# A pre-norm attention and ternary feed-forward layer on one core: fp32 weighing in the first and last group, ternary weights and the last addition moved

## The chip, the cores and the metric

One core of a Trainium2 chip. The metric is the device time of the kernel in microseconds, the median of three runs. TensorE (PE) multiplies, VectorE (DVE), ScalarE (ACT) and GpSimd (POOL) do the elementwise work, SyncE (SP) issues the loads and stores.

## The reference

x is 8 groups of 512 tokens of 128 features, fp32.

```python
def layer(x, W, b, w_up, w_down):
    n = layernorm(x)
    q, k, v = split(einsum('bsd,fd->bsf', n, W) + b, 3)
    attn = einsum('bik,bjk->bij', q, k) / 128
    attn = softmax(attn, axis=1)              # over the queries
    x = x + einsum('bij,bjk->bik', attn, v)
    h = gelu(ternary_linear(layernorm(x), w_up))    # exact gelu, 512 wide
    return x + ternary_linear(h, w_down)

def ternary_linear(x, w):
    alpha = mean(abs(w))
    w_t = sign(w) * (abs(w) > 0.5 * alpha)
    x_norm = x / (sqrt(mean(x * x, -1)) + 1e-8)
    return x_norm @ w_t.T
```

## The kernel before

The work goes in 16 steps. Steps 0 to 7 (up to A_END) are the attention of one group each, steps 8 to 15 (up to B_END) the feed-forward of one group each. A group is 4 tiles of 128 tokens. Each engine has its own program, written out by hand, and semaphores join them; an engine works through its program in order, so the order of the calls is the schedule.

Precision comes from splits: an fp32 matrix is held as an fp16 head and an fp16 rest, and a product is three fp16 matmuls (head by head, head by rest, rest by head). ACT makes the heads (x_head, kq_head, p_head, v_head, h_head), DVE the rests (x_rest, kq_rest, v_rest, h_rest), POOL the rest of the probabilities (p_rest).

The path of a group n: DVE token_stats(n) and combine_stats(n); POOL roots(n); apply_norm(n) in four tiles on POOL, or on DVE where dve_tiles(n) says so; PE transposes(n) into psT; ACT x_head(n); DVE x_rest(n). For attention then PE project_keys(n) (keys folded with queries), ACT kq_head, DVE kq_rest; PE scores(s) into the four banks psS[0..3], project_values(s) into psV; DVE maximum and exp_bias; ACT exp(s, j), one for each bank. The softmax's divisor goes into the values: DVE divide_values(s) waits for all four exps. ACT makes p_head(s, 0..2) and v_head(s), POOL p_rest(s, 0..2), DVE v_rest(s). weigh_values(s) on PE is, for each of four output tiles, nine fp16 matmuls over three key tiles and one fp32 matmul over the fourth, which isn't split (prob32). Each is 128x128 by 128 columns. DVE add_attention(s) adds the result into x and so frees psO and lets token_stats(s + 8) run.

The weighing of s runs in PE's step s + 1, behind project_values; transposes(s + 2) are queued behind it. For the last attention group it runs in step 9: after project_up(9), ahead of sum_squares(8) and project_down(8); add_attention(7) on DVE stands in step 9 ahead of h_rest(9, 0).

Feed-forward: project_up(s) (two fp16 matmuls of 512 columns into each of psS[0..3]), gelu in place on ACT, h_head and h_rest, sum_squares(s) and project_down(s) on PE with 32 fp16 matmuls of 128 columns each, mean_square(s) on DVE, root_meansq(s) on POOL, rms_reciprocal(s) and add_ffn(s) on DVE, and the store. sum_squares(s - 1), project_down(s - 1), mean_square(s - 1) and add_ffn(s - 1) run in step s. The ternary weights are made by POOL compare_below(0..1), DVE ternary(0..1) and POOL halve_ternary, all in the first two steps. keep_warm are matmuls on ones that nothing reads.

Buffers: prob holds three tiles in one copy, so exp(s, j) waits for p_rest(s - 1, j); prob32, p_hi, p_lo, v_s, v_hi and v_lo have two copies.

Of the kernel before, what the change touches and what calls it, by code (L numbers as in the profile page):

```python
# [28 lines left out]
P = 128  # L29
# [21 lines left out]
def build(nc, x_d, w_d, bcol_d, wup_d, wdn_d, out_d):  # L51
# [12 lines left out]
    with ExitStack() as ctx:  # L64
# [54 lines left out]
        prob = sb("prob", [P, P_SPLIT, TOKENS])  # L119
        prob32 = sb("prob32", [P, 2, TOKENS])  # L120
# [104 lines left out]
        def dve_tiles(n):  # L225

            if n == 0:
                return range(0, 2)
            if n == 1:
                return range(0, TILES)  # L230
            if n == A_END - 1:
                return range(0, TILES)
            return range(0, TILES) if n == A_END + 2 else range(0)
# [35 lines left out]
        def _(act):  # L269
# [40 lines left out]
            def exp(s, j):  # L310
                act.wait_ge(bias_ready, 2 * s + j // 2 + 1)
                if s >= 1 and j < P_SPLIT:
                    act.wait_ge(plo_pool, P_SPLIT * (s - 1) + j + 1)
                    if j == 0:
                        act.wait_ge(rsum_ready, s)
                out = prob[:, j, :] if j < P_SPLIT else prob32[:, s % 2, :]
                nc.scalar.activation(out, psS[j][:, :], ACT.Exp, bias=nbias[:, j:j + 1],  # L317
                                     scale=scl[:, EXP_SCALE:EXP_SCALE + 1],
                                     accum_out=psums[:, j:j + 1]).then_inc(exp_done, 1)

            def p_head(s, j):
                act.wait_ge(exp_done, 4 * s + j + 1)
                nc.scalar.copy(p_hi[:, s % 2, j, :], prob[:, j, :]).then_inc(phi_ready, 1)  # L323
# [24 lines left out]
            for s in range(A_END):  # L348
                if s == 0:
                    exp(0, 0)  # L350
                if s + 1 < A_END:
                    kq_head(s + 1)
                for j in range(1 if s == 0 else 0, TILES):
                    exp(s, j)
                for j in range(P_SPLIT):
                    p_head(s, j)
                x_head(s + 2)
                v_head(s)
            for s in range(A_END, B_END):
                if A_END < s < B_END - 1:  # L360
# [5 lines left out]
                h_head(s, 1)  # L366
                gelu(s, 3)
# [4 lines left out]
        def _(pool):  # L372
# [35 lines left out]
            def p_rest(s, j):  # L408
                pool.wait_ge(phi_ready, P_SPLIT * s + j + 1)
                nc.gpsimd.tensor_tensor(p_lo[:, s % 2, j, :], prob[:, j, :], p_hi[:, s % 2, j, :],  # L410
# [22 lines left out]
            roots(1)  # L433
            pool.wait_ge(thresholds_ready, 1)
            compare_below(0)
            compare_below(1)
            roots(2)
            apply_norm(2)
            for s in range(A_END):
                if s >= 1:  # L440
                    for j in range(P_SPLIT):
                        p_rest(s - 1, j)
# [6 lines left out]
                if s == 1:  # L449
                    halve_ternary()  # L450
            for j in range(P_SPLIT):
                p_rest(A_END - 1, j)
# [10 lines left out]
        def _(dve):  # L463
# [79 lines left out]
            def v_rest(s):  # L543
                dve.wait_ge(vhi_ready, s + 1)
# [43 lines left out]
            def add_ffn(s):  # L588
# [4 lines left out]
                for t in range(TILES):  # L593
# [57 lines left out]
                                           in1=wv_hi[:, :], op0=ALU.mult, op1=ALU.subtract).then_inc(wv_split, 1)  # L651
            apply_norm(1)
            kq_rest(0)
            token_stats(2)
            combine_stats(2)

            x_rest(1)
            for s in range(A_END):
# [15 lines left out]
                if s > 0:  # L674
                    combine_stats(s + 3)
                if s + 2 == A_END - 1:
                    apply_norm(s + 2)
                elif s > 0:
                    token_stats(s + 4)
                if s + 1 < A_END:  # L680
                    kq_rest(s + 1)
                if s == 0:
                    token_stats(s + 3)
                    combine_stats(s + 3)
                    token_stats(s + 4)
                    ternary(0)
                    ternary(1)
                if s + 2 == A_END - 1:
# [13 lines left out]
            for s in range(A_END + 1, B_END):  # L702
                if s + 1 < B_END:
# [3 lines left out]
                if s == A_END + 1:  # L707
                    add_attention(A_END - 1)
# [16 lines left out]
        def _(pe):  # L725
# [48 lines left out]
            def weigh_values(s):  # L774
                pe.wait_ge(vlo_ready, s + 1)
                pe.wait_ge(plo_pool, P_SPLIT * (s + 1))
# [4 lines left out]
                for t in range(TILES):  # L781
# [6 lines left out]
                    last = nc.tensor.matmul(psO[:, t, :], prob32[:, u, t * P:(t + 1) * P], v_s[:, u, P_SPLIT, :],  # L788
                                            start=False, stop=True)
                last.then_inc(pv_done, 1)  # L790

# [27 lines left out]
            def project_down(s):  # L819
                g = s - A_END  # L820
                if g < 2:
                    pe.wait_ge(vs_ready if g == 0 else x2_ready, GROUPS)
# [34 lines left out]
            for s in range(A_END):  # L857
# [6 lines left out]
                if s >= 1:  # L864
# [15 lines left out]
            sum_squares(B_END - 1)  # L880
# [29 lines left out]
```

## Time and profile before

| what | value |
|---|---|
| median of 3 runs | 141.78 us (141.54 to 141.92) |
| profiled execution, its own time | 140.96 us |
| span of its trace | 139.2 us |
| busy share: PE, DVE, ACT, POOL | 86%, 86%, 66%, 66% |
| mean granted TensorE clock | 0.975 |

The span is from the first to the last recorded work of the profiled execution. Times in the trace count from the span's start. A busy PE is not PE at its peak, since matmuls overlap; the spacing of their starts tells their price.

### The profile page before, as it was taken

To read this page: it belongs to the slowest core of one execution; us is meant where nothing else is said; L and a number is where in the kernel's file an instruction comes from. 1 tells how busy PE (TensorE), PEld (TensorE's weight loads), DVE (VectorE), ACT (ScalarE), POOL (GpSimd) and SP (SyncE) were. 2 spreads that over 40 slices of the span, in tenths; PEclk is the share of its full clock that TensorE was granted. 3 is DMA by queue.
4 is the path that set the end of the run, shared out by engine and by line. 5 is a ranking of instruction groups with operands and counts; after the bars stand their busy time and mean duration, and the time that the engine had idled before them with its cause. 6 is when DMAs were issued, how large, how long until landed. Compare 5 with 4: busy or idle time off the path is not lost.

```text
span 139.2 us, 3469 instructions
## 1 busy us (share of the span) xinstructions
PE 120.0 (86%) x1233; PEld 87.6 (63%) x1233; DVE 119.8 (86%) x421; ACT 91.2 (66%) x195; POOL 92.5 (66%) x149
## 2 busy tenths in 40 slices
PE   5895981999999999999979549999898989999770
PEld 1242540767869495956849224997876869788660
DVE  2998999989989898999987898089999999998933
ACT  3273295695959597885939999508494949669100
POOL 2459729889797998798898943417768698430330
PEclk9999999999999999999999965899999999999999
DMA  4990000000000000000000000000202102021022
GB/s 141 302 365 3 2 0 0 5 0 0 7 0 2 0 5 0 0 2 5 0 0 0 0 0 5 0 0 5 78 7 75 44 32 80 0 82 75 0 80 75
DMA packets 2897, 5.14 MB, mean 37 GB/s; under 512 B 448, under 2 KB 576, under 8 KB 2880
## 3 DMA queue, kind: packets, MB, share of 16 engines
q1 hardware_dynamic: 2736, 4.92, 9.9%
q8 instruction: 10, 0.16, 0.5%
q14 instruction: 7, 0.06, 0.1%
q10 hardware_dynamic: 144, 0.00, 0.1%
HBM read 2.82 MB, written 2.10 MB: 35 GB/s over the span
## 4 chain that ended last, share of the span: by engine, by line
DVE 42%; ACT 22%; issue 15%; POOL 9%; PE 7%; DMA 2%; DVEq 0%; POOLq 0%; ACTq 0%
ACT prob L317 11%; DVE psQ L525 9%; ACT p_hi L323 7%; DVE bn L470 5%; DVE xT_lo L501 5%; POOL rms L425 4%; DVE h_lo L567 4%; DVE x L594 3%; DVE xn L495 2%; DVE v_lo L545 2%; DMA x<-in_x 2%; POOL xn L404 2%; DVE mv L483 2%; DVE on_diag L578 2%; DVE tern L513 2%
## 5 line engine op out<-in xcount | busy, mean ns | idle before, releaser
L410 POOL TENSOR_TENSOR p_lo<-prob,p_hi 128x512 f16<-128x512 f32 x24 | 27.9, 1190 | 4.8 <-ACT p_hi L323 4.8
L317 ACT ACTIVATE prob<-psS,nbias,scl 128x512 f32<-128x512 f32 x32 | 24.5, 775 | 5.6 <-DVE nbias L530 5.6
L404 POOL TENSOR_SCALAR xn<-x,nmean,rstd 128x128 f32<-128x128 f32 x50 | 22.1, 455 | 8.4 <-DVE rstd L560 7.4
L567 DVE SCALAR_TENSOR_TENSOR h_lo<-h_hi,psS 128x512 f16<-128x512 f16 x32 | 20.7, 679 | 0.7 <-ACT h_hi L339 0.5
L525 DVE TENSOR_REDUCE psQ<-psS 128x1 f32<-128x512 f32 x32 | 20.6, 688 | 0.0
L785 PE MATMUL psO<-v_hi,p_hi 128*128 128x128 f16 x96 | 18.3, 223 | 1.1 <-DVE v_lo L545 1.0
L425 POOL TENSOR_TENSOR rms<-meansq,p_half 128x4 f32<-128x4 f32 x8 | 8.1, 1006 | 16.3 <-DVE on_diag L578 16.3
L332 ACT ACTIVATE psS<-psS 128x512 f32<-128x512 f32 x32 | 17.8, 599 | 1.4 <-PE psS L802 1.4
L786 PE MATMUL psO<-v_lo,p_hi 128*128 128x128 f16 x96 | 18.1, 222 | 0.0
L787 PE MATMUL psO<-v_hi,p_lo 128*128 128x128 f16 x96 | 18.1, 222 | 0.0
L339 ACT ACTIVATE h_hi<-psS 128x512 f16<-128x512 f32 x32 | 17.7, 623 | 0.0
L740 PE MATMUL psT<-ident,xn 128*128 128x128 f32 x64 | 10.8, 293 | 7.0 <-DVE xn L495 4.5
L815 PE MATMUL psQ<-h_hi 128*128 128x128 f16 x128 | 15.2, 219 | 1.0 <-DVE h_lo L567 1.0
L470 DVE BATCH_NORM_STATS2 bn<-x 128x6 f32<-128x128 f32 x64 | 13.7, 276 | 2.0 <-DMA x<-in_x 2.0
L816 PE MATMUL psQ<-h_lo,h_hi 128*128 128x128 f16 x128 | 15.2, 219 | 0.0
L788 PE MATMUL psO<-v_s,prob 128*128 128x128 f32 x64 | 14.4, 307 | 0.0
L815 PEld LDWEIGHTS psQ<-h_hi 128*128 128x128 f16 x128 | 12.5, 98 | 1.9 <-DVE h_lo L567 1.2
L392 POOL TENSOR_TENSOR root<-mv,p_half 128x8 f32<-128x8 f32 x8 | 13.1, 1636 | 0.7
L801 PE MATMUL psS<-xT_hi,tern 128*128 128x512 f16 x32 | 13.1, 409 | 0.5 <-DVE h_lo L567 0.5
L740 PEld LDWEIGHTS psT<-ident,xn 128*128 128x128 f32 x64 | 7.1, 145 | 10.1 <-DVE xn L495 5.5
L323 ACT CAST p_hi<-prob 128x512 f16<-128x512 f32 x24 | 13.3, 629 | 0.0
L501 DVE SCALAR_TENSOR_TENSOR xT_lo<-psT,xT_hi 128x512 f16<-128x512 f32 x16 | 10.9, 682 | 2.6 <-ACT xT_hi L302 1.8
(119 smaller groups left out, 342.0 us busy)
## 6 DMA issues: line engine op xcount, KB each, us to landing
x<-in_x SPq DMA_DIRECT2D x8, 256.0 KB, 5.1
out<-x SPq DMA_DIRECT2D x8, 256.0 KB, 2.0
ffn_w<-in_w_up_t SPq DMA_DIRECT2D x1, 256.0 KB, 4.4
ffn_w<-in_w_down_t SPq DMA_DIRECT2D x1, 256.0 KB, 4.6
w_nat<-in_w SPq DMA_DIRECT2D x1, 192.0 KB, 2.9
b_col<-in_b_cols ACTq DMA_DIRECT2D x1, 1.5 KB, 3.1
```

The source lines that it names most:

```text
L317: nc.scalar.activation(out, psS[j][:, :], ACT.Exp, bias=nbias[:, j:j + 1], scale=scl[:, EXP_SCALE:EXP_SCALE + 1], accum_out=psums[:, j:j + ...
L323: nc.scalar.copy(p_hi[:, s % 2, j, :], prob[:, j, :]).then_inc(phi_ready, 1)
L404: last = nc.gpsimd.tensor_scalar(xn[:, u, t * D:(t + 1) * D], x[:, n % GROUPS, t * D:(t + 1) * D], nmean[:, u, t:t + 1], rstd[:, u, t:t + ...
L410: nc.gpsimd.tensor_tensor(p_lo[:, s % 2, j, :], prob[:, j, :], p_hi[:, s % 2, j, :], ALU.subtract).then_inc(plo_pool, 1)
L470: last = nc.vector.bn_stats(bn[:, n % 2, t, :], x[:, n % GROUPS, t * D:(t + 1) * D])
L525: nc.vector.tensor_reduce(nmax[:, j:j + 1], psS[j][:, :], AX.X, ALU.max, negate=True).then_inc(max_done, 1)
L567: nc.vector.scalar_tensor_tensor(out=h_lo[:, s % 2, c, :], in0=h_hi[:, s % 2, c, :], scalar=-1.0 / S_H, in1=psS[c][:, :], op0=ALU.mult, op ...
L740: last = nc.tensor.transpose(psT[:, t * P:(t + 1) * P], xn[:, n % 2, t * D:(t + 1) * D], ident[:, :])
L785: nc.tensor.matmul(psO[:, t, :], hi, v_hi[:, u, j, :], start=(j == 0), stop=False)
L786: nc.tensor.matmul(psO[:, t, :], hi, v_lo[:, u, j, :], start=False, stop=False)
L787: nc.tensor.matmul(psO[:, t, :], lo, v_hi[:, u, j, :], start=False, stop=False)
L815: nc.tensor.matmul(out, hi, hi, start=(c == 0), stop=False)
```

## The change

In words: the weighing of groups 0 and 7 is done by weigh_whole, which multiplies the fp32 probabilities (all four key tiles) by the fp32 values, 16 matmuls of 128 columns, with no p_head, v_head, p_rest and v_rest for these two groups. prob becomes four tiles in two copies; exp(s, 0) waits for the weighing of s - 2 in place of p_rest. weigh_whole(7) is cut in two: output tiles 0 and 1 between project_up(8) and project_up(9), tiles 2 and 3 behind project_down(8); transposes(10) go behind project_up(9). ternary(0) moves to DVE's step 7, ternary(1) behind step 7, halve_ternary behind apply_norm(10) on POOL, and PE waits for them where it uses them. apply_norm(1) is shared by DVE and POOL, apply_norm(10) goes from DVE to POOL. compare_below(1), token_stats, combine_stats, x_rest(1), x_rest(10), x_head(10) and add_attention(7) change places.

```diff
@@ buffers and shares
-        prob = sb("prob", [P, P_SPLIT, TOKENS])
-        prob32 = sb("prob32", [P, 2, TOKENS])
+        prob = sb("prob", [P, 2, TILES, TOKENS])
@@ dve_tiles(n)
             if n == 1:
-                return range(0, TILES)
-            if n == A_END - 1:
-                return range(0, TILES)
-            return range(0, TILES) if n == A_END + 2 else range(0)
+                return range(0, 2)
+            return range(0, TILES) if n == A_END - 1 else range(0)
+        def splits(s):
+            return max(0, min(s, A_END - 2))
@@ ACT
             def exp(s, j):
                 act.wait_ge(bias_ready, 2 * s + j // 2 + 1)
-                if s >= 1 and j < P_SPLIT:
-                    act.wait_ge(plo_pool, P_SPLIT * (s - 1) + j + 1)
-                    if j == 0:
+                if j == 0:
+                    if s >= 1:
                         act.wait_ge(rsum_ready, s)
+                    if s >= 2:
+                        act.wait_ge(pv_done, s - 1)
@@ ACT, step s < A_END
-                for j in range(P_SPLIT):
-                    p_head(s, j)
+                if 0 < s < A_END - 1:
+                    for j in range(P_SPLIT):
+                        p_head(s, j)
                 x_head(s + 2)
-                v_head(s)
+                if 0 < s < A_END - 1:
+                    v_head(s)
             for s in range(A_END, B_END):
-                if A_END < s < B_END - 1:
+                if A_END + 1 < s < B_END - 1:
                     x_head(s + 1)
...
                 h_head(s, 1)
+                if s == A_END + 1:
+                    x_head(s + 1)
@@ POOL
             roots(1)
+            apply_norm(1)
             pool.wait_ge(thresholds_ready, 1)
             compare_below(0)
-            compare_below(1)
             roots(2)
             apply_norm(2)
+            compare_below(1)
...
-                    for j in range(P_SPLIT):
-                        p_rest(s - 1, j)
+                    if s >= 2:
+                        for j in range(P_SPLIT):
+                            p_rest(s - 1, j)
...
-                if s == 1:
-                    halve_ternary()
-            for j in range(P_SPLIT):
-                p_rest(A_END - 1, j)
+            apply_norm(A_END + 2)
+            halve_ternary()
             roots(A_END + 3)
@@ DVE
+            token_stats(2)
             apply_norm(1)
             kq_rest(0)
-            token_stats(2)
             combine_stats(2)
-            x_rest(1)
...
                 maximum(s, 0)
+                if s == 0:
+                    x_rest(1)
                 maximum(s, 1)
...
-                if s >= 1:
+                if s >= 2:
                     v_rest(s - 1)
...
-                if s > 0:
+                if s == A_END - 1:
+                    ternary(0)
+                if s > 3:
                     combine_stats(s + 3)
                 if s + 2 == A_END - 1:
                     apply_norm(s + 2)
+                elif s > 3:
+                    token_stats(s + 4)
                 elif s > 0:
-                    token_stats(s + 4)
+                    token_stats(s + 3)
                 if s + 1 < A_END:
                     kq_rest(s + 1)
                 if s == 0:
                     token_stats(s + 3)
+                if s <= 3:
                     combine_stats(s + 3)
-                    token_stats(s + 4)
-                    ternary(0)
-                    ternary(1)
-                if s + 2 == A_END - 1:
+                if s == 3 or s + 2 == A_END - 1:
                     token_stats(s + 4)
...
             norm_reciprocal(A_END + 2)
-            apply_norm(A_END + 2)
-            v_rest(A_END - 1)
             combine_stats(A_END + 3)
+            ternary(1)
...
-                if s + 1 < B_END:
+                if s > A_END + 1 and s + 1 < B_END:
                     x_rest(s + 1)
...
-                if s == A_END + 1:
-                    add_attention(A_END - 1)
                 h_rest(s, 0)
                 mean_square(s - 1)
                 h_rest(s, 1)
                 h_rest(s, 2)
+                if s == A_END + 1:
+                    x_rest(s + 1)
...
+                if s == A_END + 1:
+                    add_attention(A_END - 1)
                 rms_reciprocal(s - 1)
@@ PE
+            def weigh_whole(s, tiles):
+                pe.wait_ge(exp_done, TILES * (s + 1))
+                pe.wait_ge(vs_ready, s + 1)
+                if s >= 1:
+                    pe.wait_ge(x2_ready, s)
+                for t in tiles:
+                    for j in range(TILES):
+                        p = prob[:, s % 2, j, t * P:(t + 1) * P]
+                        last = nc.tensor.matmul(psO[:, t, :], p, v_s[:, s % 2, j, :], start=(j == 0),
+                                                stop=(j == TILES - 1))
+                if TILES - 1 in tiles:
+                    last.then_inc(pv_done, 1)
...
-                if s >= 1:
+                if s == 1:
+                    weigh_whole(0, range(TILES))
+                elif s > 1:
                     weigh_values(s - 1)
                 if s + 2 <= A_END:
                     transposes(s + 2)
-            pe.wait_ge(tern_ready, 2)
-            pe.wait_ge(half_ready, 1)
             transposes(A_END + 1)
+            pe.wait_ge(tern_ready, 1)
             project_up(A_END)
+            weigh_whole(A_END - 1, range(0, 2))
             for s in range(A_END + 1, B_END):
-                if s + 1 < B_END:
+                if s > A_END + 1 and s + 1 < B_END:
                     transposes(s + 1)
                 project_up(s)
                 if s == A_END + 1:
-                    weigh_values(A_END - 1)
+                    transposes(s + 1)
                 sum_squares(s - 1)
+                if s == A_END + 1:
+                    pe.wait_ge(tern_ready, 2)
+                    pe.wait_ge(half_ready, 1)
                 project_down(s - 1)
+                if s == A_END + 1:
+                    weigh_whole(A_END - 1, range(2, TILES))
```

## Rows read from the trace of the kernel before

**Rows 1.** The page's granted TensorE clock, tenths, 40 equal slices of the span

```profile
PEclk9999999999999999999999965899999999999999
```

**Rows 2.** Timeline of DVE, one attention step: start, us, line, operation, idle before

```profile
31.22 0.69 DVE L501 SCALAR_TENSOR_TENSOR xT_lo<-psT,xT_hi 128x512 f16<-128x512 f32 x1 [0.44 <-ACT xT_hi L302]
...
36.96 0.75 DVE L550 SCALAR_TENSOR_TENSOR x<-psO,scl,x 128x512 f32<-128x512 f32 x1 [0.17 <-PE psO L788]
...
38.96 0.69 DVE L501 SCALAR_TENSOR_TENSOR xT_lo<-psT,xT_hi 128x512 f16<-128x512 f32 x1 [0.44 <-ACT xT_hi L302]
```

**Rows 3.** Timeline of DVE, steps 0 and 1

```profile
10.86 1.68 DVE L495 TENSOR_SCALAR xn<-x,nmean,rstd 128x128 f32<-128x128 f32 x4 [0.46 <-POOL rstd L389]
...
19.71 0.84 DVE L470 BATCH_NORM_STATS2 bn<-x 128x6 f32<-128x128 f32 x4
20.47 2.29 DVE L513 SCALAR_TENSOR_TENSOR tern<-ffn_w,scl,t_lt 128x512 f16<-128x512 f32 x2
...
23.49 0.68 DVE L501 SCALAR_TENSOR_TENSOR xT_lo<-psT,xT_hi 128x512 f16<-128x512 f32 x1
```

**Rows 4.** Timeline of ACT, steps 0 and 1

```profile
16.46 0.78 ACT L317 ACTIVATE prob<-psS,nbias,scl 128x512 f32<-128x512 f32 x1 [2.58 <-DVE nbias L530]
...
19.96 1.67 ACT L323 CAST p_hi<-prob 128x512 f16<-128x512 f32 x3
...
25.09 0.60 ACT L308 ACTIVATE kq_hi<-psT 128x512 f16<-128x512 f32 x1 [0.97 <-PE psT L749]
26.00 0.78 ACT L317 ACTIVATE prob<-psS,nbias,scl 128x512 f32<-128x512 f32 x1 [0.32 <-DVE nbias L530]
```

**Rows 5.** Timeline of PE, step 1, and one pair of step 9

```profile
24.23 0.39 PE L747 MATMUL psT<-xT_hi,m_hi 128*128 128x512 f16 x1 [2.87 <-DVE xT_lo L501]
...
25.89 0.23 PE L785 MATMUL psO<-v_hi,p_hi 128*128 128x128 f16 x1 [0.17 <-DVE v_lo L545]
...
27.96 0.44 PE L788 MATMUL psO<-v_s,prob 128*128 128x128 f32 x2
28.24 0.22 PE L785 MATMUL psO<-v_hi,p_hi 128*128 128x128 f16 x1
...
28.74 0.44 PE L788 MATMUL psO<-v_s,prob 128*128 128x128 f32 x2
29.20 0.63 PE L740 MATMUL psT<-ident,xn 128*128 128x128 f32 x4
...
87.34 0.74 PE L788 MATMUL psO<-v_s,prob 128*128 128x128 f32 x2
```

**Rows 6.** A stretch: length, then busy us of each engine, clock, DMA

```profile
81.50:82.00 0.50, 0.50 (x3) 0.50 (x4) 0.50 (x5) 0.50 (x3) 0.00 (x0) 0.50 0.00 0
```

**Rows 7.** Timelines of PE, ACT and DVE, steps 7 to 10

```profile
76.19 0.60 PE L740 MATMUL psT<-ident,xn 128*128 128x128 f32 x4
...
77.76 0.61 ACT L304 ACTIVATE xT_hi<-psT 128x512 f16<-128x512 f32 x1
...
78.25 0.52 ACT L327 CAST v_hi<-v_s 128x384 f16<-128x384 f32 x1
...
79.41 1.94 DVE L495 TENSOR_SCALAR xn<-x,nmean,rstd 128x128 f32<-128x128 f32 x4
...
80.08 1.56 ACT L332 ACTIVATE psS<-psS 128x512 f32<-128x512 f32 x3
...
81.40 1.12 PE L740 MATMUL psT<-ident,xn 128*128 128x128 f32 x4 [2.88 <-DVE xn L495]
...
83.66 1.28 DVE L567 SCALAR_TENSOR_TENSOR h_lo<-h_hi,psS 128x512 f16<-128x512 f16 x2 [0.20 <-ACT h_hi L339]
...
90.48 0.75 DVE L550 SCALAR_TENSOR_TENSOR x<-psO,scl,x 128x512 f32<-128x512 f32 x1 [3.88 <-PE psO L788]
...
92.26 0.29 DVE L578 SCALAR_TENSOR_TENSOR on_diag<-psQ,ident 128x128 f32<-128x128 f32 x1 [0.44 <-PE psQ L816]
...
97.19 0.68 DVE L501 SCALAR_TENSOR_TENSOR xT_lo<-psT,xT_hi 128x512 f16<-128x512 f32 x1
```

More of the change, by code:

```diff
@@ L311, in exp @@
                 act.wait_ge(bias_ready, 2 * s + j // 2 + 1)
-                if s >= 1 and j < P_SPLIT:
-                    act.wait_ge(plo_pool, P_SPLIT * (s - 1) + j + 1)
-                    if j == 0:
+                if j == 0:
+                    if s >= 1:
                         act.wait_ge(rsum_ready, s)
-                out = prob[:, j, :] if j < P_SPLIT else prob32[:, s % 2, :]
-                nc.scalar.activation(out, psS[j][:, :], ACT.Exp, bias=nbias[:, j:j + 1],
+                    if s >= 2:
+                        act.wait_ge(pv_done, s - 1)
+                nc.scalar.activation(prob[:, s % 2, j, :], psS[j][:, :], ACT.Exp, bias=nbias[:, j:j + 1],
                                      scale=scl[:, EXP_SCALE:EXP_SCALE + 1],
@@ L322, in p_head @@
                 act.wait_ge(exp_done, 4 * s + j + 1)
-                nc.scalar.copy(p_hi[:, s % 2, j, :], prob[:, j, :]).then_inc(phi_ready, 1)
+                nc.scalar.copy(p_hi[:, s % 2, j, :], prob[:, s % 2, j, :]).then_inc(phi_ready, 1)
             def v_head(s):
@@ L408, in p_rest @@
             def p_rest(s, j):
-                pool.wait_ge(phi_ready, P_SPLIT * s + j + 1)
-                nc.gpsimd.tensor_tensor(p_lo[:, s % 2, j, :], prob[:, j, :], p_hi[:, s % 2, j, :],
+                pool.wait_ge(phi_ready, P_SPLIT * splits(s - 1) + j + 1)
+                nc.gpsimd.tensor_tensor(p_lo[:, s % 2, j, :], prob[:, s % 2, j, :], p_hi[:, s % 2, j, :],
                                         ALU.subtract).then_inc(plo_pool, 1)
@@ L543, in v_rest @@
             def v_rest(s):
-                dve.wait_ge(vhi_ready, s + 1)
+                dve.wait_ge(vhi_ready, splits(s))
                 nc.vector.tensor_tensor(v_lo[:, s % 2, :, :], v_s[:, s % 2, 0:P_SPLIT, :], v_hi[:, s % 2, :, :],
@@ L774, in weigh_values @@
             def weigh_values(s):
-                pe.wait_ge(vlo_ready, s + 1)
-                pe.wait_ge(plo_pool, P_SPLIT * (s + 1))
+                pe.wait_ge(vlo_ready, splits(s))
+                pe.wait_ge(plo_pool, P_SPLIT * splits(s))
                 pe.wait_ge(exp_done, TILES * (s + 1))
@@ L787, in weigh_values @@
                         nc.tensor.matmul(psO[:, t, :], lo, v_hi[:, u, j, :], start=False, stop=False)
-                    last = nc.tensor.matmul(psO[:, t, :], prob32[:, u, t * P:(t + 1) * P], v_s[:, u, P_SPLIT, :],
+                    last = nc.tensor.matmul(psO[:, t, :], prob[:, u, P_SPLIT, t * P:(t + 1) * P], v_s[:, u, P_SPLIT, :],
                                             start=False, stop=True)
                 last.then_inc(pv_done, 1)
+            def weigh_whole(s, tiles):
[10 more added lines that the diff above has]
+                    last.then_inc(pv_done, 1)
             def project_up(s):
@@ L820, in project_down @@
                 g = s - A_END
-                if g < 2:
-                    pe.wait_ge(vs_ready if g == 0 else x2_ready, GROUPS)
+                if g == 0:
+                    pe.wait_ge(vs_ready, GROUPS)
+                elif g == 1:
+                    pe.wait_ge(x2_ready, GROUPS)
                 else:
```

## The prediction

> **What bounds the kernel now.** I read the clock line of the profile page first [rows 1]: TensorE holds its full clock in every slice but three just behind the middle, so one stretch is special. Then the chain of waits and the timelines of one steady attention step [rows 2]. A step is a loop over engines: x_rest(s+1) on DVE, two maxima and exp_bias, four exps and three p_heads on ACT (1.67 us for the three [rows 4]), x_head, and x_rest again. It starts at 31.22 and again at 38.96, so its period is 7.74 us, and DVE waits 0.17 us for the weighing and 0.44 us for x_head in it: 0.61 us of slack. PE is not what it waits for. In the second half DVE sets the pace without pauses. So I look for what the change takes out of three places: the start up to the second step's exps, the weighing of group 0, and the passage from attention to feed-forward.
>
> **The start (steps 0 and 1).** I follow the new order with the old durations.
> 1. apply_norm(1) was four DVE tiles, from 10.86, 1.68 us [rows 3]. Now DVE does two (0.84) and POOL two. token_stats(2) goes into the 0.46 us pause ahead of them, so the tiles start near 11.1 and end near 11.95, 0.6 earlier than 12.54. kq_rest(0) takes 0.6, to 12.55. Before the first maximum DVE no longer does token_stats(2) and x_rest(1); it waits for the first three score matmuls (0.22 each and 0.17 of draining, to 13.4). Then maximum, x_rest(1), maximum, 0.6 each, and exp_bias with its hand-over, 0.3: first exp at 15.56 for 16.46 [rows 4], 0.90 earlier. POOL's compare_below(1) moves behind apply_norm(2), so xn(2) is early enough for a transpose 0.9 earlier.
> 2. ACT: the three p_heads of step 0 (1.66) and its v_head go, so x_head(2) stands where they began, 19.96 less 0.90: 19.06.
> 3. DVE: token_stats(4) (0.84) and both ternaries (2.29 together) no longer stand between combine_stats(3) and divide_values(0) [rows 3]. DVE now waits for exp(0,3) and its sum, about 19.2; the reciprocal takes 0.2, v_s 19.45 to 20.05, then x_rest(2) at 20.05 for 23.49: 3.44 earlier. project_keys(2) started 0.74 behind it (24.23 [rows 5]), now 20.79, kq_head 0.86 later (25.09 [rows 4]) with 0.49 until the next one can start: exp(1,0) at 22.14. It was 26.00; 3.86 earlier.
> 4. Now the price. weigh_values(0) is 36 fp16 matmuls and 4 fp32 ones; weigh_whole(0) is 16 fp32 ones. Nine fp16 take 28.24 to 28.74, 0.056 each; an fp32 one, shown as two records, 27.96 to 28.24, 0.28 [rows 5]. Before: 36 x 0.056 + 4 x 0.28 = 3.12. Now 16 x 0.28 = 4.45, which I take. No fp32 ones stand back to back in this trace; the lower bound is the 0.22 that remains if a change of type costs one fp16 slot: 3.5. The upper bound is the half-clock record pair, 0.74 against 0.44, so 0.58 each.
> 5. keys and values of step 1 take 24.23 to 25.89 less 0.17 idle and 0.17 of draining: 1.32 [rows 5]. So weigh_whole(0) runs 22.11 to 26.56. transposes(3) is queued behind it, and scores(2), project_keys(3), kq_head(3) and exp(2,0) behind that. They started from 29.20; now 26.56, **2.64 earlier**. DVE's add_attention(0) waits for it too, with divide_values(1) and x_rest(3) behind (36.96 to 38.96 less 0.44 is 1.56 [rows 2]), so x_rest(3) at about 28.2 for 31.22; at exp(2,0) PE's path is the later one. ACT alone would have given 3.86; the weighing gives back 1.2.
>
> The Trainium skill (FP8 and Floating Point Precision, TensorE Precision Notes) has true fp32 as four passes through the array. The trace shows 0.28, which is five fp16 slots, where that rule would make it four, 0.22; by the rule step 5's weighing would be 3.6 and the gain there about 3.5. Either way it speaks against the change: three fp16 matmuls (0.17) become one fp32.
>
> **Steps 2 to 6.** The loop of [rows 2] is kept. The new wait of exp(s,0) for the weighing of s-2 is met by some 4 us: add_attention(1), behind that weighing, is at 36.96, and exp(3,0) comes some 2.5 (23.49 to 26.00) after 38.96. The wait for p_lo goes, but p_lo was not last. combine_stats moves behind kq_rest; POOL needs it a step later, so nothing. token_stats lost in step 0 returns in step 3 as a second one: 0.84 and a gap of 0.05 against a slack of 0.61, so 0.25 lost. First half: 2.64 - 0.25 = **2.4 earlier**.
>
> **The middle**, in the old trace's clock time, from [rows 7].
> 1. ternary(0) comes into DVE's step 7. It costs 1.15 while POOL is busy, maybe 0.7 while it idles. add_attention(6) had a pause ahead of it, so at most 0.4 is pushed. DVE isn't last there.
> 2. ACT: x_head(9) started at 77.76, held by the p_heads. These are gone; now it waits for transposes(9), 76.19 + 0.60: start 76.84, so 0.92 earlier. v_head (0.52) is gone too. gelu(8,0), after the table load, at 78.65 for 80.08: **1.43 earlier**.
> 3. DVE had apply_norm(10) (1.94) and v_rest there; POOL, free of three p_rest, takes the norm (its 1.8 from about 79.2, so xn(10) stays near 81.0) and then halves tern (0.6). DVE does ternary(1), 1.15, and is at h_rest(8,0) before ACT's h_head is. The last two h_rests ran 83.66 to 84.94; now to 83.5.
> 4. PE: project_up(8) ends as before, 76.19 + 0.45 of transposes + 8 x 0.22, near 78.4. Now two tiles of weigh_whole(7), 2.2 us, to 80.6. The 2.88 us pause before the 81.40 transposes shrinks to one under 1 us. The old trace has the granted clock at 0.50 (1.2 GHz) in 81.5 to 82.0 [rows 6], behind that pause, and at full (2.4 GHz) again from the slice after 87 [rows 1]. A pause as long stands before 24.23 [rows 5] and the clock held in its slice [rows 1]. With less than 1 us I take it to hold; the rival is below. project_up(9) follows h_rest(8,c), its last pair 83.5 to 83.95; transposes(10) to 84.4; sum_squares(8), 32 x 0.056 = 1.78, to 86.18; mean_square(8) at 86.35. It was at 92.26, since weigh_values(7) and half clock lay before it: **5.9 earlier**.
> 5. DVE from mean_square(8) to x_rest(11): 92.26 to 97.19, 4.93. Now x_rest(10) (0.6) and add_attention(7) (0.66, so far in the shade of a 3.88 wait at 90.48) come into this stretch: 6.2, and 0.1 for gaps. x_rest(11) at 92.65 for 97.19: **4.5 earlier**. PE meanwhile: project_down(8) 1.78, two more tiles 2.2, to 90.16; add_attention(7) is due at about 90.75, so 0.4 us to spare.
>
> From x_rest(11) on the code is the old one and DVE is full; all later work moves along. The stores, a smaller load, move too.
>
> **Sum.** 2.4 + 4.5 = 6.9. The profiled execution took 140.96 us with a span of 139.2; so span 132.3, time 134.1. The median of the runs is 141.78, 0.82 above the profiled one, so I predict **134.9 us**, 4.9% less. What a measurement here can't tell from no change is 0.3%, 0.4 us.
>
> **The rivals.**
> - *fp32 matmuls back to back take 0.22* (place: step 5 of the start). ACT then sets that step: 3.86 instead of 2.64, so 1.2 more: 133.7. For: each pass alone would be two fp16 slots. Against: the only spacing shown is 0.28. Chance 0.13.
> - *The clock still falls in the middle.* For: PE between 80.6 and 84 has work for some 60% of the time only. Against: a 0.8 us pause in every step so far did no harm. If it is at half from 81.5, project_up's last pair loses 0.43, the transposes 0.45, sum_squares up to 1.78; with recovery inside the latter 2.1 in all. Time 137.0. Chance 0.11.
> - *The start gives less* (a wait I don't see takes the first 1 to 2 us back: x of group 2 not landed by 10.3, POOL late with xn(2) or xn(3), contention of POOL and DVE). For: two ternaries cost 2.29 under POOL's load, POOL gets more work early. Against: ACT, not POOL, is last there. About 136.4. Chance 0.14.
> - *Slower than before*: one mechanism, the price W of one fp32 matmul in a row of them. The first half loses 16 x (W - 0.28), the middle as much less some 1.4 of shade (0.9 of PE idle, 0.4 before add_attention). 6.9 + 1.4 = 32 x (W - 0.28) gives W = 0.54 as the point where it decides; at the half-clock bound of 0.58 the time is 143.1. For: 0.58 has a row. Against: it needs half clock in both weighings. Chance 0.02.
> - *Forecast as it stands* (134.0 to 135.8): chance 0.60.
>
> **Numbers.** The likeliest is 134.9. The range goes from the fast fp32 case, 133.5, to past the clock case, 137.4, leaving out about 1 in 10 above. Faster by over 0.3%: all but the last case and a rest, 0.97; within 0.3%: 0.01; slower: 0.02.
>
> **What would show it.** First exp near 15.6; x_rest(2) near 20; a DVE line free of ternaries there; transposes(3) near 26.6, behind 16 fp32 matmuls of 4.45; period 7.74 kept; gelu(8,0) about 3.8 before 80.08; clock at full in all slices after the middle; x_rest(11) near 90.3. The prediction is wrong if fp32 matmuls are spaced otherwise than 0.28, if a slice behind the middle has a lower clock, or if a new wait appears at exp(s,0) for the weighing.

## The result and the profile after

The changed kernel takes 132.94 us in the median (132.70 to 134.24, four runs) and the kernel before 141.66 us on the same chip; the ratio is 0.941 [0.934, 0.949]. The forecast was 134.9 us with a range from 133.5: the direction is right, and the gain is 8.7 us where 6.9 were forecast.

The profiled execution took 132.70 us with a span of 130.9 us, 8.3 us less than before. The page of the changed kernel, span, busy shares and granted clock:

```profile
span 130.9 us, 3391 instructions
...
PE 117.5 (90%) x1209; PEld 87.4 (67%) x1209; DVE 114.9 (88%) x413; ACT 87.5 (67%) x187; POOL 87.9 (67%) x149
...
PEclk9999999999999999999999999999999999999997
```

The three slices of low clock behind the middle [rows 1] are gone.

**Start.** ACT, then DVE, then PE of the changed kernel. Each row is start, duration, engine, line, operation; a bracket is the idle time before it and what ended it.

```profile
15.40 0.78 ACT L318 ACTIVATE prob<-psS,nbias,scl 128x512 f32<-128x512 f32 x1 [2.24 <-DVE nbias L535]
...
22.06 0.78 ACT L318 ACTIVATE prob<-psS,nbias,scl 128x512 f32<-128x512 f32 x1
...
29.95 0.77 ACT L318 ACTIVATE prob<-psS,nbias,scl 128x512 f32<-128x512 f32 x1
```

```profile
19.89 0.68 DVE L506 SCALAR_TENSOR_TENSOR xT_lo<-psT,xT_hi 128x512 f16<-128x512 f32 x1
...
25.78 0.75 DVE L555 SCALAR_TENSOR_TENSOR x<-psO,scl,x 128x512 f32<-128x512 f32 x1 [0.64 <-PE psO L810]
...
27.29 0.69 DVE L506 SCALAR_TENSOR_TENSOR xT_lo<-psT,xT_hi 128x512 f16<-128x512 f32 x1
```

```profile
20.62 0.39 PE L756 MATMUL psT<-xT_hi,m_hi 128*128 128x512 f16 x1 [0.32 <-DVE xT_lo L506]
...
21.95 3.79 PE L810 MATMUL psO<-v_s,prob 128*128 128x128 f32 x32
25.58 0.60 PE L749 MATMUL psT<-ident,xn 128*128 128x128 f32 x4
```

The first exp is at 15.40 (forecast 15.56), x_rest(2) at 19.89 (20.05), exp(1,0) at 22.06 (22.14). The weighing of group 0 is one row of 32 records, two for each matmul. The transposes start 3.63 us behind it, so one fp32 matmul in a row costs 0.227 us; the forecast had 0.28 and 4.45 us. transposes(3) are 3.62 us earlier than in [rows 5], not 2.64, and exp(2,0) is 3.78 us earlier (33.73 in the trace of before).

**Step 3**, with its second token_stats, on DVE of the changed kernel:

```profile
39.80 0.67 DVE L524 SCALAR_TENSOR_TENSOR kq_lo<-psT,kq_hi 128x512 f16<-128x512 f32 x1
40.39 0.37 DVE L488 BATCH_NORM_AGGREGATE mv<-bn 128x2 f32<-128x6 f32 x4
40.67 0.84 DVE L475 BATCH_NORM_STATS2 bn<-x 128x6 f32<-128x128 f32 x4
41.43 0.73 DVE L555 SCALAR_TENSOR_TENSOR x<-psO,scl,x 128x512 f32<-128x512 f32 x1
...
42.28 0.69 DVE L543 SCALAR_TENSOR_TENSOR v_s<-psV,rsums 128x512 f32<-128x512 f32 x1
42.90 0.69 DVE L506 SCALAR_TENSOR_TENSOR xT_lo<-psT,xT_hi 128x512 f16<-128x512 f32 x1
```

Both waits of [rows 2], 0.17 and 0.44 us, are gone, and x_rest(5) comes 7.74 us behind x_rest(4) (35.16), which is the old period. The step absorbed it whole.

**Middle.** PE, ACT and DVE of the changed kernel, steps 7 to 10:

```profile
74.57 1.95 PE L810 MATMUL psO<-v_s,prob 128*128 128x128 f32 x16
77.89 0.38 PE L824 MATMUL psS<-xT_hi,tern 128*128 128x512 f16 x1 [1.37 <-DVE h_lo L572]
...
80.32 0.60 PE L749 MATMUL psT<-ident,xn 128*128 128x128 f32 x4
...
84.33 2.00 PE L810 MATMUL psO<-v_s,prob 128*128 128x128 f32 x16
```

```profile
69.39 0.78 ACT L318 ACTIVATE prob<-psS,nbias,scl 128x512 f32<-128x512 f32 x1 [2.41 <-DVE nbias L535]
...
74.95 1.56 ACT L333 ACTIVATE psS<-psS 128x512 f32<-128x512 f32 x3
```

```profile
75.24 0.72 DVE L518 SCALAR_TENSOR_TENSOR tern<-ffn_w,scl,t_lt 128x512 f16<-128x512 f32 x1
77.05 1.28 DVE L572 SCALAR_TENSOR_TENSOR h_lo<-h_hi,psS 128x512 f16<-128x512 f16 x2 [1.09 <-ACT h_hi L340]
...
82.74 0.29 DVE L583 SCALAR_TENSOR_TENSOR on_diag<-psQ,ident 128x128 f32<-128x128 f32 x1 [1.01 <-PE psQ L839]
...
87.03 0.73 DVE L555 SCALAR_TENSOR_TENSOR x<-psO,scl,x 128x512 f32<-128x512 f32 x1
...
88.93 0.68 DVE L506 SCALAR_TENSOR_TENSOR xT_lo<-psT,xT_hi 128x512 f16<-128x512 f32 x1
```

Against [rows 7], with the 3.79 us that exp(7,0) is early (69.39 for 73.18) taken off: gelu(8,0) comes 1.34 us earlier (forecast 1.43), mean_square(8) 5.73 (forecast 5.9), x_rest(11) 4.47 (forecast 4.5). add_attention(7) waits for nothing, where it had waited 3.88 us. PE's pause is 1.37 us, more than the "under 1" of the forecast (the half ahead of it takes 1.8 us, not 2.2), and the clock held. From x_rest(11), 8.26 us earlier, the rest moves along.

### The profile page after: what moved, and what is told of

It is laid out like the page before. It is cut to its first block, busy times and chain, and to the rows that moved or that the text cites. A ratio compares the mean times of both kernels' runs of the same rounds, so it can differ in the third digit from the quotient of the medians.

```text
span 130.9 us, 3391 instructions
## 1 busy us (share of the span) xinstructions
PE 117.5 (90%) x1209; PEld 87.4 (67%) x1209; DVE 114.9 (88%) x413; ACT 87.5 (67%) x187; POOL 87.9 (67%) x149
## 4 chain that ended last, share of the span: by engine, by line
DVE 39%; ACT 19%; issue 14%; PE 13%; POOL 10%; DMA 2%; DVEq 0%; POOLq 0%
ACT prob L318 10%; DVE psQ L530 7%; DVE xT_lo L506 5%; DVE bn L475 5%; DVE h_lo L572 4%; POOL rms L430 4%; ACT p_hi L324 4%; DVE x L599 3%; PE psO L810 3%; POOL xn L409 3%; DMA x<-in_x 2%; DVE mv L488 2%; DVE v_lo L550 2%; DVE on_diag L583 2%; DVE v_s L543 2%
## 5 line engine op out<-in xcount | busy, mean ns | idle before, releaser
L409 POOL TENSOR_SCALAR xn<-x,nmean,rstd 128x128 f32<-128x128 f32 x56 | 25.3, 464 | 8.7 <-DVE rstd L565 6.8
L415 POOL TENSOR_TENSOR p_lo<-prob,p_hi 128x512 f16<-128x512 f32 x18 | 20.3, 1157 | 5.3 <-ACT p_hi L324 5.3
L794 PE MATMUL psO<-v_hi,p_hi 128*128 128x128 f16 x72 | 13.3, 220 | 0.9 <-DVE v_lo L550 0.8
L824 PE MATMUL psS<-xT_hi,tern 128*128 128x512 f16 x32 | 12.2, 380 | 1.7 <-DVE h_lo L572 1.7
L795 PE MATMUL psO<-v_lo,p_hi 128*128 128x128 f16 x72 | 13.3, 219 | 0.0
L796 PE MATMUL psO<-v_hi,p_lo 128*128 128x128 f16 x72 | 13.3, 219 | 0.0
L839 PEld LDWEIGHTS psQ<-h_lo,h_hi 128*128 128x128 f16 x128 | 12.5, 98 | 0.7
L778 PE MATMUL psS<-xT_hi,kq_hi 128*128 128x512 f16 x32 | 12.1, 379 | 0.0
L779 PE MATMUL psS<-xT_lo,kq_hi 128*128 128x512 f16 x32 | 12.1, 379 | 0.0
L780 PE MATMUL psS<-xT_hi,kq_lo 128*128 128x512 f16 x32 | 12.1, 379 | 0.0
```

The source lines that it names most:

```text
L409: last = nc.gpsimd.tensor_scalar(xn[:, u, t * D:(t + 1) * D], x[:, n % GROUPS, t * D:(t + 1) * D], nmean[:, u, t:t + 1], rstd[:, u, t:t + ...
L415: nc.gpsimd.tensor_tensor(p_lo[:, s % 2, j, :], prob[:, s % 2, j, :], p_hi[:, s % 2, j, :], ALU.subtract).then_inc(plo_pool, 1)
L794: nc.tensor.matmul(psO[:, t, :], hi, v_hi[:, u, j, :], start=(j == 0), stop=False)
L839: last = nc.tensor.matmul(out, hi, lo, start=False, stop=(c == FC - 1))
```

## The experiments

Theory A, in the expectations, is what the trace of after had suggested: an fp32 matmul in a row costs four fp16 slots, and PE's pauses decide the clock. Each gives its rivals. Times are medians; the kernel before ran beside each set at 140.83, 140.92 and 141.70 us.

### What an fp32 matmul costs

**before_fp32_paired**: the kernel before, with each odd output tile beginning with its fp32 matmul, so that two stand side by side.

```diff
                 for t in range(TILES):
+                    if t % 2 == 1:
+                        nc.tensor.matmul(psO[:, t, :], prob32[...], v_s[...], start=True, stop=False)
                     for j in range(P_SPLIT):
...
+                    if t % 2 == 0:
                         last = nc.tensor.matmul(psO[:, t, :], prob32[...], v_s[...], start=False, stop=True)
```

> The kernel before; in each weighing the fp32 matmul of the output tiles 1 and 3 is put ahead of their nine fp16 ones, so two fp32 matmuls stand together, twice, instead of four alone. Theory A: an fp32 matmul costs 0.222 us (four fp16 slots) and a change of type costs one slot more (0.055), so a pair takes 0.50 where two alone took 0.56, and a weighing takes 3.0 instead of 3.12. Theory B (the forecast's): each costs 0.28 wherever it stands, pair 0.56, weighing 3.12. The time of the kernel moves by under 0.5 us under both; the spacing in the trace decides.

Measured: 140.85 us, ratio 0.995 [0.990, 0.999], about half a per cent less and at most one. PE in its trace, a pair between fp16 matmuls:

```profile
35.21 0.44 PE L794 MATMUL psO<-v_s,prob 128*128 128x128 f32 x2
35.49 0.39 PE L784 MATMUL psO<-v_s,prob 128*128 128x128 f32 x2
35.71 0.22 PE L789 MATMUL psO<-v_hi,p_hi 128*128 128x128 f16 x1
```

The first takes 0.28 us and the second 0.22. The 0.28 of [rows 5] was right for an fp32 matmul behind an fp16 one: it holds one slot (0.055 us) that belongs to the change of type. In a row it is paid once.

The profiled execution shows something else that bears on the clock below. Its mean clock is 0.963, lower than the 0.975 of before. This is its clock line, and the restart of PE in front of the additional fall:

```profile
PEclk9999699999999999999999965899999999999999
```

```profile
12.56 0.66 PE L740 MATMUL psT<-ident,xn 128*128 128x128 f32 x4 [1.63 <-DVE xn L495]
```

The clock is at 0.50 (1.2 GHz) from 14 to 16 us of this execution, behind a pause of 1.63 us. The kernel before has that pause too, 1.62 us in its profiled execution, and the clock held there. Behind the 2.88 us ahead of project_keys(2) it held in both.

**after_twice_group0**: the weighing of group 0 is done twice, 32 fp32 matmuls in a row.

```diff
                 if s == 1:
-                    weigh_whole(0, range(TILES))
+                    weigh_whole(0, range(TILES - 1))
+                    weigh_whole(0, range(TILES - 1))
+                    weigh_whole(0, range(TILES - 1, TILES), False)
+                    weigh_whole(0, range(TILES - 1, TILES))
```

> The kernel after; the weighing of group 0 is done twice (32 fp32 matmuls, the second 16 overwrite the first). Theory A: the weighing is last in step 1 and has no cover, at 0.227 us a matmul: transposes(3) 3.6 later, span 130.9 + 3.6 = 134.5, time about 136.3 against 132.9. Theory B: ACT is last there since the matmuls were cheap, with at least 0.5 of cover: span at most 134.0. Theory C: a long row of fp32 matmuls gets dearer (0.28): 4.5 plus 0.9 later, span 136.3.

Measured: 136.58 us, ratio 0.970 [0.962, 0.977], span 134.5 us, 3.6 more than after. PE and then DVE:

```profile
21.96 7.36 PE L810 MATMUL psO<-v_s,prob 128*128 128x128 f32 x64
29.16 0.60 PE L749 MATMUL psT<-ident,xn 128*128 128x128 f32 x4
```

```profile
29.37 0.75 DVE L555 SCALAR_TENSOR_TENSOR x<-psO,scl,x 128x512 f32<-128x512 f32 x1 [4.21 <-PE psO L810]
```

32 matmuls take 7.20 us, 0.225 each, and all of the additional 3.6 us arrives at the end. So the weighing of group 0 lies bare on the path, and an error in its price is an error in the forecast. It also answers the slower rival: a longer row doesn't raise the price towards 0.54.

**after_group0_split**: after with the fp16 splits back for group 0 alone.

```diff
 def splits(s):
-    return max(0, min(s, A_END - 2))
+    return max(0, min(s + 1, A_END - 1))
-  if 0 < s < A_END - 1: p_head(s, j), v_head(s)
+  if s < A_END - 1:     p_head(s, j), v_head(s)
-  if s >= 2: p_rest(s - 1, j); v_rest(s - 1)
+  if s >= 1: p_rest(s - 1, j); v_rest(s - 1)
-  if s == 1: weigh_whole(0, range(TILES))
-  elif s > 1: weigh_values(s - 1)
+  if s >= 1: weigh_values(s - 1)
```

> The kernel after; group 0 is weighed with the splits again (three p_heads, v_head, three p_rests, v_rest; 36 fp16 and 4 fp32 matmuls), all else kept. Theory A: x_head(2) comes 1.55 later behind the p_heads, v_rest adds 0.45 to DVE's step 1, the weighing is 0.5 shorter but ends later since it starts later: exp(1,0) 1.5 later, x_rest(3) 1.4 later, span 132.3. Theory B: the new order of DVE alone makes the gain of the start and fp32 is neutral (0.5 of longer matmuls against it): span within 0.3 of 130.9.

Measured: 134.11 us, ratio 0.952 [0.945, 0.958], span 132.3 us. DVE:

```profile
21.10 0.69 DVE L506 SCALAR_TENSOR_TENSOR xT_lo<-psT,xT_hi 128x512 f16<-128x512 f32 x1 [1.14 <-ACT xT_hi L303]
...
28.84 0.69 DVE L506 SCALAR_TENSOR_TENSOR xT_lo<-psT,xT_hi 128x512 f16<-128x512 f32 x1 [0.44 <-ACT xT_hi L303]
```

ACT's p_heads hold x_head(2) again, x_rest(2) waits 1.14 us for it, and x_rest(3) is 1.55 us later than in after. Unsplit, group 0 is worth 1.4 us of span. PE takes longer for it; ACT and DVE, which were last, take less.

### What the two halves and the clock are worth

**after_weighing7_whole**: all four tiles of weigh_whole(7) behind project_up(9), none behind project_up(8).

```diff
             project_up(A_END)
-            weigh_whole(A_END - 1, range(0, 2))
...
                 if s == A_END + 1:
+                    weigh_whole(A_END - 1, range(TILES))
                     transposes(s + 1)
...
-                if s == A_END + 1:
-                    weigh_whole(A_END - 1, range(2, TILES))
```

> The kernel after; all four output tiles of the last weighing (still fp32) stand behind project_up(9), where the kernel before had them, so PE pauses about 3.3 us behind project_up(8). Theory A (place and clock both count): mean_square(8) comes 3.6 later by the place alone, and the clock falls to 1.2 GHz behind the pause, which costs another 1.5 to 3.5: span 136 to 138. Theory B (place alone, clock holds): span 134.5. Theory C (neither, the gain of the middle came from ACT and DVE): span under 132.

Measured: 137.27 us, ratio 0.974 [0.967, 0.980], span 135.5 us. PE, then the windows (length, busy us of PE, PEld, DVE, ACT and POOL, granted clock, DMA), then DVE:

```profile
77.95 0.38 PE L824 MATMUL psS<-xT_hi,tern 128*128 128x512 f16 x1 [3.15 <-DVE h_lo L572]
...
81.09 4.00 PE L810 MATMUL psO<-v_s,prob 128*128 128x128 f32 x32
```

```profile
78.00:79.00 1.00, 1.00 (x4) 0.28 (x4) 0.80 (x2) 1.00 (x4) 0.85 (x4) 0.61 0.00 0
79.00:81.00 2.00, 2.00 (x6) 0.79 (x5) 1.91 (x8) 1.65 (x5) 1.41 (x1) 0.50 0.00 0
82.00:84.00 2.00, 2.00 (x20) 2.00 (x19) 0.28 (x1) 0.05 (x1) 0.86 (x3) 1.00 0.00 0
```

```profile
87.34 0.29 DVE L583 SCALAR_TENSOR_TENSOR on_diag<-psQ,ident 128x128 f32<-128x128 f32 x1 [5.06 <-PE psQ L839]
```

Without the half in it the pause is 3.15 us, and behind it the clock is at 0.50 (1.2 GHz) until the weighing is under way. mean_square(8) is 4.6 us later than in after: 3.6 of it is the whole weighing (16 x 0.227) now ahead of sum_squares(8), and 1.0 is left for the clock. Most of that is seen in project_up(9), which starts at 77.95 and is followed by the weighing at 81.09, 3.14 us where after takes 2.43 (77.89 to 80.32). So the place costs what both theories A and B say, and the clock costs less than theory A's 1.5 to 3.5: the span lies between the two. The first half does two things in one place: it is hidden work, and it fills the pause.

**after_group7_split**: after with the splits back for group 7, both halves in the places of after.

```diff
 def splits(s):
-    return max(0, min(s, A_END - 2))
+    return max(0, min(s, A_END - 1))
-  if 0 < s < A_END - 1: p_head(s, j), v_head(s)
+  if 0 < s:             p_head(s, j), v_head(s)
+  POOL: p_rest(A_END - 1, 0..2) ahead of apply_norm(A_END + 2)
+  DVE:  v_rest(A_END - 1) ahead of ternary(1)
-  weigh_whole(A_END - 1, ...)
+  weigh_values(A_END - 1, ...)
```

> The kernel after; group 7 is weighed with the splits again, its two halves in the same places. Theory A: p_heads and v_head push the table load and gelu(8,0) 1.3 later, and PE's first half waits for p_lo, so project_up(9) and mean_square(8) come 1.3 to 1.6 later; the clock may fall behind the pause of about 2.0 us: span 132.2 to 132.6, or 133.5 with the clock down. Theory B: the clock and the new places make the gain of the middle and the splits cost nothing: span 131.0.

Measured: 135.02 us (134.22 to 135.40), ratio 0.955 [0.949, 0.961], span 133.5 us. PE and the windows:

```profile
77.97 0.22 PE L797 MATMUL psO<-v_hi,p_hi 128*128 128x128 f16 x1 [3.04 <-issue]
```

```profile
78.00:80.00 2.00, 2.00 (x21) 1.94 (x22) 1.70 (x3) 2.00 (x6) 2.00 (x4) 0.67 0.00 0
80.00:82.00 2.00, 2.00 (x7) 0.83 (x7) 1.94 (x6) 1.09 (x3) 1.77 (x5) 0.50 0.00 0
```

The row names no releaser, but the first half can't start before POOL's p_rests, the last of which ends at 77.87, and DVE's v_rest. So the pause is 3.04 us and the clock falls. Unsplit, group 7 is worth 2.1 us of median time, 2.6 us of the profiled span: the half is ready when the pause begins. One of the four executions has a mean clock of 0.995, where the profiled one has 0.986, and its span is 132.4 us. By the comparison of these two, some 1.1 of the 2.6 us go with the clock and 1.5 with the splits, as theory A had them.

**before_filled_pause**: the kernel before with 12 matmuls that nothing reads (512 columns each) in the pause behind project_up(8).

```diff
             project_up(A_END)
+            pe.wait_ge(x2_ready, A_END - 1)
+            for _ in range(12):
+                nc.tensor.matmul(psO[...], big[:, 0:P], big[:, :], start=True, stop=True)
```

> The kernel before; 12 matmuls of 512 columns on ones that nothing reads fill PE's pause behind project_up(8) (78.4 to about 81.0). Theory A: the lower clock of the middle comes from that pause and costs time: the granted clock stays at full, sum_squares(8) ends about 1.8 earlier, x_rest(11) too, span 137.4. Theory B: the lower clock lies beside waits of DVE and costs nothing: span 139.2 with the clock at full. Theory C: the clock falls all the same.

Measured: 139.62 us (139.19 to 140.19), ratio 0.988 [0.981, 0.996]. The fill, the clock of its page, and a window of its trace:

```profile
79.30 2.75 PE L874 MATMUL psO<-big 128*128 128x512 f16 x12
```

```profile
PEclk9999999689999999999999999999999999999998
```

```profile
26.00:30.00 4.00, 4.00 (x45) 3.91 (x44) 3.03 (x12) 3.99 (x10) 3.32 (x7) 0.70 0.00 0
```

The clock behind the middle held: counted from transposes(9), x_rest(11) came 1.7 us earlier than in before (96.42 - 77.14 against 97.19 - 76.19). Two of the four executions have the span of 137.4 us that theory A gave. But this execution shows a fall that the profile of before doesn't, behind the other long pause, the 2.87 us ahead of project_keys(2) [rows 5]: x_rest(3) is at 32.00, 0.8 us later than in [rows 2]. That raised a question the forecast had not asked.

**before_filled_both**: the same 12 matmuls in both pauses.

```diff
                 scores(s)
+                if s == 1:
+                    idle_matmuls(12)
...
             project_up(A_END)
+            pe.wait_ge(x2_ready, A_END - 1)
+            idle_matmuls(12)
```

> The kernel before; 12 matmuls on ones fill each of PE's two pauses of 2.9 us, behind scores(1) and behind project_up(8). Theory A: the clock falls behind the middle pause always and behind the early one in some executions, 0.8 us each time, which is why the runs of the kernel before lie apart (spans of 138.6 to 140.3 at clocks 0.987 to 0.960): now every run has nearly full clock, spans of 137.4 within 0.3, time 139.2. Theory B: the spread has another source: spans from 137.4 to 139 at full clock.

Measured: 139.36 us (139.27 to 139.72, six runs), ratio 0.985 [0.980, 0.990]. Its clock line:

```profile
PEclk9999999999999999999999999999999999999999
```

Its spans are 137.4 to 137.8 us, at mean clocks of 0.994 and more. Those of the kernel before beside it are 138.5 us at a mean clock of 0.987 to 140.5 at 0.964, but two at 0.975 have 139.7 where the profiled one has 139.2 at the same clock. So much of the spread goes with the clock, and not all of it. With both pauses filled the kernel takes 1.5% less (2.1 us). The middle pause accounts for 1.7 us of it in before_filled_pause. How often the clock falls behind the early one isn't shown: that fall stands in one trace, and the other execution with an additional fall, in before_fp32_paired, has it at 14 to 16 us, at a pause that no run filled. The change has neither of the two filled ones: they are 0.32 and 1.37 us now.

### What the ternary weights are worth

**after_ternaries_back**: both ternaries in step 0 again.

```diff
-                if s == A_END - 1:
-                    ternary(0)
...
             combine_stats(A_END + 3)
-            ternary(1)
...
                 if s <= 3:
                     combine_stats(s + 3)
+                if s == 0:
+                    ternary(0)
+                    ternary(1)
```

> The kernel after; ternary(0) and ternary(1) run on DVE at the end of step 0 again. Theory A: DVE had only 0.33 us of pause there, so divide_values(0), x_rest(2) and exp(1,0) come later by their 1.5 (POOL idle) to 2.3 (POOL busy) less 0.33: span 132.1 to 132.9. The middle gains nothing back, since DVE waits 1.09 us for h_head there. Theory B: ACT is last in step 1 and they are covered: span 131.0.

Measured: 133.81 us (133.61 to 133.86), ratio 0.947 [0.942, 0.952], span 131.8 us. DVE:

```profile
18.70 1.38 DVE L518 SCALAR_TENSOR_TENSOR tern<-ffn_w,scl,t_lt 128x512 f16<-128x512 f32 x2
...
20.80 0.68 DVE L506 SCALAR_TENSOR_TENSOR xT_lo<-psT,xT_hi 128x512 f16<-128x512 f32 x1
```

x_rest(2) is 0.91 us later and so is the end: more than theory B's nothing and less than theory A's 1.2 to 2.0. The two took 2.29 us in [rows 3], with POOL's p_rests beside them, and 1.38 here without. As in after (0.74 and 0.72 each), they are cheap wherever POOL's p_rest isn't running.

### What is left in the new kernel

**after_xhead_early**: x_head moves ahead of the last p_head.

```diff
-                    for j in range(P_SPLIT):
+                    for j in range(P_SPLIT - 1):
                         p_head(s, j)
                 x_head(s + 2)
+                if 0 < s < A_END - 1:
+                    p_head(s, P_SPLIT - 1)
```

> The kernel after; in steps 1 to 6 x_head(s+2) stands ahead of the third p_head on ACT. Theory A (the loop of an attention step is what sets its period of 7.74, and PE has 0.25 of slack in it): x_head 0.5 earlier, DVE's 0.36 to 0.44 wait for it goes, the period falls to 7.5 where PE becomes last: span 129.5. Theory B: x_head is then held by the transposes or by DVE's add_attention, or the weighing by the later p_lo: span 130.9 or more.

Measured: 132.84 us, ratio 0.940 [0.935, 0.945]: no change. DVE and POOL:

```profile
36.79 0.97 DVE L552 TENSOR_TENSOR v_lo<-v_s,v_hi 128x384 f16<-128x384 f32 x1
```

```profile
33.96 3.38 POOL L417 TENSOR_TENSOR p_lo<-prob,p_hi 128x512 f16<-128x512 f32 x3 [0.75 <-ACT p_hi L324]
```

x_rest(4) no longer waits, but v_rest now starts while POOL's p_rest runs and takes 0.97 us, 0.55 in after. What ACT gave, the overlap took, in every second step: those with a v_rest of 0.96 to 1.03 us take 7.90 to 8.46 us (8.13 from 35.00 to 43.13), those with 0.53 to 0.55 us take 7.21 to 7.47. The six from x_rest(3) to x_rest(9) come to 46.63 us here and to 46.79 in after.

**after_middle**: combine_stats(12) and x_rest(10) ahead of mean_square(8), into its 1.01 us wait.

```diff
+                if s == A_END + 1:
+                    combine_stats(s + 3)
+                    x_rest(s + 1)
                 mean_square(s - 1)
                 h_rest(s, 1)
                 h_rest(s, 2)
-                if s == A_END + 1:
-                    x_rest(s + 1)
```

> The kernel after; in step 9 combine_stats(12) and x_rest(10) stand ahead of mean_square(8) on DVE, in its 1.01 us of waiting for sum_squares(8). Theory A (DVE is last from mean_square(8) to x_rest(11)): 0.9 us leave that stretch, 0.2 comes back as a wait for the weighing at add_attention(7): x_rest(11) 0.7 earlier, span 130.2. Theory B (PE's weighing is last there): 130.9.

Measured: 133.13 us (132.70 to 134.09), ratio 0.942 [0.936, 0.948]: no change. The first 20 us of its profiled execution ran 0.85 us late; with that taken off, x_rest(11) is 0.63 us earlier, as theory A had it, but x_rest(12) isn't. In step 10 DVE has to wait, 0.16 us for ACT's h_head and then for PE:

```profile
91.18 0.29 DVE L583 SCALAR_TENSOR_TENSOR on_diag<-psQ,ident 128x128 f32<-128x128 f32 x1 [0.23 <-PE psQ L840]
```

**after_loop**: the edit of after_xhead_early, and exp_bias(s, 0) ahead of v_rest.

```diff
+                exp_bias(s, 0)
                 if s >= 2:
                     v_rest(s - 1)
-                exp_bias(s, 0)
```

> The kernel after; x_head(s+2) ahead of the third p_head as in the run before, and exp_bias(s,0) ahead of v_rest(s-1). Theory A: the gain of the early x_head was eaten by v_rest, which took 0.97 instead of 0.55 while POOL's p_rest ran, with the exps queued behind; with exp_bias first the period of steps 2 to 6 falls from 7.74 toward PE's own work of 7.5: span 129.7 to 130.3. Theory B: PE (scores, keys, kq_head) is last at the exps anyway: period stays 7.74, span 130.9.

Measured: 132.63 us (132.40 to 133.81), ratio 0.939 [0.933, 0.945]. From x_rest(2) to x_rest(9) it takes 53.85 us (21.32 to 75.17), after 54.19 (19.89 to 74.08): 0.34 us over seven steps, too little for the measurement.

**after_loop_middle**: both edits together.

```diff
+ the edits of after_loop and of after_middle
```

> Both edits together. The places are apart, so the gains add: span of the kernel after less both: 129.0 to 129.6 if both theories A hold, 130.2 if only the one of the middle does.

Measured: 132.88 us (132.27 to 134.00), ratio 0.940 [0.933, 0.947], not to be told from after. None of the four shows the gain of its theory A in its time, and none beats the changed kernel.

## Why the prediction missed on the fast side

**The step that failed** is item 4 of the start, "an fp32 one ... 0.28": the price of a matmul between fp16 ones was carried to 16 in a row. It is 0.227 us there, so the weighing takes 3.63 us for 4.45, 0.82 less. The pair in before_fp32_paired shows why: 0.28, then 0.22. It was a rival with a chance of 0.13, and the forecast gave 3.6 us and a gain of about 3.5 for it in a side remark, measured 3.63 and 3.62. The rival had ACT set the step then, with 3.86; PE is still last, as after_twice_group0 shows. The lower bound in the forecast's own words, "the 0.22 that remains if a change of type costs one fp16 slot", was the truth. The choice went to the row at hand, but that row was of another situation. The Trainium skill (FP8 and Floating Point Precision, TensorE Precision Notes) has true fp32 as four passes; the trace agrees, 0.225 to 0.227 us against four fp16 slots of 0.056.

**The second term** is step 3, where 0.25 us was to be lost and nothing was. DVE's slack in the step was counted as 0.61 us from the brackets of two waits, and the added token_stats as 0.89 from its duration and a gap. Both should be taken from start to start. The token_stats took 0.76 so (40.67 to 41.43). And an instruction of DVE that doesn't wait starts 0.07 to 0.08 us before the one ahead of it ends (39.80 + 0.67 against 40.39, 42.28 + 0.69 against 42.90), while the two that waited in [rows 2] gave that up beside their brackets. The slack was therefore 0.61 + 0.15 = 0.76 us, and the added work just filled it.

**The third** is the step from the profiled execution to the median. The forecast carried 0.82 us over; for the changed kernel it is 0.24 (132.94 - 132.70). The likely cause is the clock, and it isn't shown for the runs behind that median, whose clocks aren't on record. Of the 31 executions of the kernel before that ran beside the experiments, 11 have mean clocks of 0.960 to 0.964 and spans of 139.9 to 140.6 us, where the profiled one has 0.975 and 139.2. An additional fall costs about that much: 0.8 us behind the early pause in before_filled_pause, and x_rest(2) is 1.1 us late (24.57 for 23.49) behind the fall in before_fp32_paired. The changed kernel has mean clocks of 0.992 to 0.996 in all four executions. The profile alone gave no sign of it; the forecast's remark that "the clock held in its slice" was true of one execution and was taken for a rule.

**The sum.** The forecast's span was 132.3 us, the measured one is 130.9: 0.82 from the fp32 price, 0.25 from step 3, 0.16 from an earlier first exp and 0.17 on the way from transposes(3) to exp(7,0), of which 0.13 is exp(2,0) following kq_head's start by 0.50 us where it was 0.63; together 1.40. With 0.58 of offset that is the miss of 1.96 us. The low end of the range, 133.5, reached to the first of the three terms alone.

**What was right.** The start, to within 0.16 us at each named point up to exp(1,0); that PE ends last in step 1 and the old period returns; the middle, 4.47 us for 4.5; the clock at full behind it. The two pauses over 3 us of after_weighing7_whole and after_group7_split each had the clock fall, so the clock rival was a real danger that the early half averts. The rival with a weaker start didn't come, and the slower one is refuted, at 0.225 us in a row of 32.

## What to carry to other kernels

Before the duration of one instruction is multiplied, look at what stood beside it: a price between others of another type holds a change of type that a row pays once. Work that is ready at once is best put where an engine would pause, since it is hidden there, and it kept the clock here. Slack and added work are counted from start to start, not from durations and brackets; where a kernel's runs spread, look at the spans and clocks of all runs and not only at the one profiled. And a faster engine in a steady loop gives nothing when its work slides beside a neighbour that slows it.

## What the runs showed of the hardware

- The granted clock fell in the middle behind pauses of 2.88, 3.04 and 3.15 us and not behind one of 1.37. Behind the early pause of 2.87 us it held in the profiled execution of before and fell in that of before_filled_pause. Behind one of 1.62 us it held in before, and behind the same one, 1.63 us, it fell in before_fp32_paired. So in this kernel the length of the pause alone doesn't decide.
- Beside POOL's p_rest, v_rest took 0.97 us for 0.55, and a ternary 1.15 for 0.69.
- The first 20 us vary between executions by up to 1.4 us (x_rest(2) at 19.89 in after and 21.32 in after_loop, whose edits act only in later steps). In after_loop most of it is TensorE at half speed for longer, which the granted clock of the windows, 1.00 throughout, doesn't show. The row below stands at 0.63 us with the next start 0.43 behind it; the same matmul in after, at 7.42, took 0.38 us with the next start 0.27 behind. x_rest(0) is then at 10.32 for 9.30. In after_middle 0.5 us came from a load of weights that landed later. What decides either isn't shown.

```profile
8.17 0.63 PE L739 MATMUL psS<-big 128*128 128x512 f16 x1
```
